# Eight of 25 node tiles turned and multiplied inside the edge loop of a graph layer

## What was changed

Tiles 0 to 7 are turned and multiplied inside the edge loop. A turn takes a step (and a bank of the ring) after slots 227, 247, ... 367, and the product one after slots 235, 255, ... 375. VectorE copies the turned tile over p_lo of the same tile and the product over agg_all, both with a predicated copy that keeps the old contents unless the edges are in the usual order; a new check ahead of the loop decides that, and a second path does these tiles behind the loop otherwise. The node stage then has 17 tiles to turn and multiply, in the old order; its products go to four banks instead of two, ScalarE copies the first five turned tiles in its first four rounds and each later one four rounds ahead of the tile's own, and the logits of the first eight tiles are made by two operations. SyncE loads five experts' weights after tiles 4, 8, 12, 16 and 20 and three after the last tile.

```diff
 NODE_TILES = 25
+IN_LOOP, NODE_AT, NODE_EVERY, PRODUCT_AFTER = 8, 227, 20, 8
 HALF_PERIOD = 4
...
+    P_HALVES = PARTS * (NT - READY)
+    HALVES = P_HALVES + KD + 1
+    steps = []
+    for j in range(NS):
+        steps.append(("slot", j))
+        if half_after(j) is not None and half_after(j) < HALVES:
+            steps.append(("half", half_after(j)))
+        for kind, at in (("turn", NODE_AT), ("product", NODE_AT + PRODUCT_AFTER)):
+            if j >= at and (j - at) % NODE_EVERY == 0 and (j - at) // NODE_EVERY < IN_LOOP:
+                steps.append((kind, (j - at) // NODE_EVERY))
+    step_at = {what: k for k, what in enumerate(steps)}
+    EXTRA = len(steps) - NS
+
+    def closed_before(t):
+
+        at = step_at["turn", t]
+        seeded = max(k for k in range(at) if steps[k][0] == "slot") - FIRST_SEED_AHEAD
+        return max(j for j in range(GROUP - 1, NS, GROUP) if step_at["slot", j] < seeded) + 1
+
+    LAST_OK = min(closed_before(t) - NODE_EVERY * t for t in range(IN_LOOP))
...
+                    dve.wait_ge(s_const, 14)
+                    then(dve.tensor_tensor(too_late[:, 0:IN_LOOP], base[0][:, 1:IN_LOOP + 1], last_ok[:, 0:IN_LOOP], ALU.is_gt))
+                    now()
+                    then(dve.tensor_reduce(latest[:, :], too_late[:, 0:IN_LOOP], AX.X, ALU.max))
...
+                    then(dve.tensor_tensor(unsorted[:], unsorted[:], latest[:, :], ALU.max))
+                    now()
+                    then(dve.tensor_scalar(in_order[:], unsorted[:], 0.0, None, ALU.is_equal))
...
+        def aggT_of(t):
+
+            return p_lo[:, t, :].bitcast(F32)
...
+                def keep_node(kind, t):
+
+                    full = z_bank[step_at[kind, t] % FIRST_RING]
+                    if kind == "turn":
+                        dve.wait_ge(s_node_ps, 2 * t + 1)
+                        dve.copy_predicated(aggT_of(t), in_order[:].to_broadcast([P, H]), full).then_inc(s_lo, 1)
+                    else:
+                        dve.wait_ge(s_node_ps, 2 * t + 2)
+                        dve.copy_predicated(node_sum(t), in_order[:].to_broadcast([P, D + NEXP]), full[:, 0:D + NEXP]).then_inc(s_lo, 1)
...
+                def turn_node(t):
+
+                    at = step_at["turn", t]
+                    wait_after(pe, s_lo, at - FIRST_RING)
+                    wait_after(pe, s_seed, max(j for what, j in steps[:at] if what == "slot"))
+                    for h in range(KH):
+                        ins = pe.matmul(z_bank[at % FIRST_RING][:, h * P:(h + 1) * P], agg_all[:, t, h * P:(h + 1) * P], ident[:],
+                                        start=(h == 0), stop=True, is_transpose=True, skip_group_check=True)
+                    ins.then_inc(s_node_ps, 1)
+
+                def node_product(t):
+
+                    at = step_at["product", t]
+                    full = z_bank[at % FIRST_RING]
+                    if t == 0:
+                        wait_after(pe, s_lo, step_at["half", HALVES - 1])
+                    wait_after(pe, s_lo, max(at - FIRST_RING, step_at["turn", t]))
+                    for k in range(KH):
+                        pe.matmul(full[:, 0:D + NEXP], aggT_of(t)[:, k * P:(k + 1) * P], w2g[:, k, :],
+                                  start=(k == 0), stop=(k == KH - 1), skip_group_check=True)
+                    rest(full, D + NEXP).then_inc(s_node_ps, 1)
...
-                        if k + HALF_AHEAD < len(steps) and steps[k + HALF_AHEAD][0] == "half":
-                            half_product(steps[k + HALF_AHEAD][1])
+                        ahead, m = steps[k + HALF_AHEAD] if k + HALF_AHEAD < len(steps) else ("none", 0)
+                        if ahead == "half":
+                            half_product(m)
+                        if ahead == "turn":
+                            turn_node(m)
+                        if ahead == "product":
+                            node_product(m)
...
+        late_bank = [agg_ps[:, 0, :], agg_ps[:, 1, :], bank7[:], bank[2][:]]
...
+                EARLY_EXPERTS = 5
...
-                    if t % 3 == 2 and t // 3 < NEXP:
-                        load_expert(t // 3)
+                    if t % 4 == 0 and 0 < t <= 4 * EARLY_EXPERTS:
+                        load_expert(t // 4 - 1)
                 store_xt(NT - 1)
+                for e in range(EARLY_EXPERTS, NEXP):
+                    load_expert(e)
...
+                then(dve.tensor_tensor(logit[:, 0:IN_LOOP, :], agg_all[:, 0:IN_LOOP, D:D + NEXP],
+                                       rdeg[:, 0:IN_LOOP].unsqueeze(2).to_broadcast([P, IN_LOOP, NEXP]), ALU.mult))
+                now()
+                dve.tensor_tensor(logit[:, 0:IN_LOOP, :], logit[:, 0:IN_LOOP, :], x_gain[:, 0:IN_LOOP, :], ALU.add).then_inc(s_logit, IN_LOOP)
+
                 def residual(t):
-                    dve.wait_ge(s_gnn, t + 1)
-                    dve.scalar_tensor_tensor(out=logit[:, t, :], in0=agg_ps[:, t % 2, D:D + NEXP], scalar=rdeg[:, t:t + 1],
-                                             in1=x_gain[:, t, :], op0=ALU.mult, op1=ALU.add).then_inc(s_logit, 1)
+                    y = agg_all[:, t, :]
+                    if t >= IN_LOOP:
+                        y = late_bank[(t - IN_LOOP) % len(late_bank)]
+                        dve.wait_ge(s_gnn, t - IN_LOOP + 1)
+                        dve.scalar_tensor_tensor(out=logit[:, t, :], in0=y[:, D:D + NEXP], scalar=rdeg[:, t:t + 1],
+                                                 in1=x_gain[:, t, :], op0=ALU.mult, op1=ALU.add).then_inc(s_logit, 1)
                     dve.wait_ge(s_res, t + 1)
-                    dve.scalar_tensor_tensor(out=x_all[:, t, :], in0=agg_ps[:, t % 2, 0:D], scalar=rdeg[:, t:t + 1],
+                    dve.scalar_tensor_tensor(out=x_all[:, t, :], in0=y[:, 0:D], scalar=rdeg[:, t:t + 1],
                                              in1=x_all[:, t, :], op0=ALU.mult, op1=ALU.add).then_inc(s_x1, 1)
...
+                turned = 0
                 for i in range(NT + 2):
-                    if i < NT:
-                        copy_aggT(i)
+                    while turned < min(NT - IN_LOOP, max(min(len(late_bank) + 1, i + 2), i - 3)):
+                        copy_aggT(turned)
+                        turned += 1
...
-                def turn_agg(t):
-                    wait_count(pe, s_aggT, t - 1)
+                def turn_agg(r):
+                    wait_count(pe, s_aggT, r - 1)
                     for k in range(KH):
-                        ins = pe.transpose(bank[t % 2][:, k * P:(k + 1) * P], agg_all[:, t, k * P:(k + 1) * P], ident[:])
+                        ins = pe.transpose(bank[r % 2][:, k * P:(k + 1) * P], agg_all[:, IN_LOOP + r, k * P:(k + 1) * P], ident[:])
                     ins.then_inc(s_aggT_ps, 1)
 
-                def product(t):
-                    pe.wait_ge(s_aggT, t + 1)
-                    wait_count(pe, s_x1, t - 1)
+                def product(r):
+                    pe.wait_ge(s_aggT, r + 1)
+                    if r >= len(late_bank):
+                        pe.wait_ge(s_x1, IN_LOOP + r - len(late_bank) + 1)
                     for k in range(KH):
-                        ins = pe.matmul(agg_ps[:, t % 2, 0:D + NEXP], aggT[:, t % 2, k * P:(k + 1) * P], w2g[:, k, :],
+                        ins = pe.matmul(late_bank[r % len(late_bank)][:, 0:D + NEXP], aggT[:, r % 2, k * P:(k + 1) * P], w2g[:, k, :],
                                         start=(k == 0), stop=(k == KH - 1))
                     ins.then_inc(s_gnn, 1)
 
                 turn_agg(0)
                 pe.wait_ge(s_w2g, 16)
-                for i in range(1, NT + 1):
-                    if i < NT:
-                        turn_agg(i)
-                    product(i - 1)
+                for r in range(1, NT - IN_LOOP + 1):
+                    if r < NT - IN_LOOP:
+                        turn_agg(r)
+                    product(r - 1)
```

More of the change, by code:

```diff
@@ L175, in build @@
         unsorted = sb("unsorted", [P, 1], F32, edge_ctx)
+        in_order = sb("in_order", [P, 1], I32, edge_ctx)
         tsort = sb("tsort", [P, SC], F32, edge_ctx)
@@ L190, in build @@
         soonest = whole("soonest", [P, 1], F32, a_ctx)
+        last_ok = whole("last_ok", [P, 32], F32, a_ctx)
+        too_late = whole("too_late", [P, 32], F32, a_ctx)
+        latest = whole("latest", [P, 1], F32, a_ctx)
         too_short = whole("too_short", [P, 32], F32, a_ctx)
@@ L360, in build, with node_sum @@
         s_rel = [sem(f"s_rel{k}") for k in range(REL_RING)]
+        def node_sum(t):
+            return agg_all[:, t, 0:D + NEXP]
         def stay_awake(pe, n):
@@ L452, in _ @@
                     pool.memset(pad_i[0:1, k, :], -k).then_inc(s_const, 1)
+                pool.iota(last_ok[:, :], pattern=[[NODE_EVERY, 32]], base=LAST_OK, channel_multiplier=0,
+                          allow_small_or_imprecise_dtypes=True).then_inc(s_const, 1)
                 pool.memset(tile_hot[:].bitcast(F32), 0.0).then_inc(s_bc, 1)
@@ L833, in build @@
```

(53 more changed lines are left out.)

## The computation

```python
x_n = _layernorm(x)                                   # (3125, 256)
feat = concatenate([x_n[tgt], x_n[src] - x_n[tgt]])   # per edge
h = relu(feat @ W1 + b1)                              # hidden 512
msg = h @ W2 + b2                                     # 256
out = segment_sum(msg, tgt) / (deg + 1e-08)
x = x + out
# then, on layernorm(x): 8 experts (256 -> 512 -> 256, gelu), the top 2 of each node,
# weighted by a softmax of their two logits, and added to x
```

## Where the time went without the edit

| what | value |
|---|---|
| median of 3 runs | 1057.31 us (1053.04 to 1059.45) |
| the profiled execution | 1057.25 us, its span 1055.5 us |
| TensorE, VectorE, ScalarE, GpSimd busy | 85%, 61%, 61%, 57% |
| edge loop | about 105 to 748 us |
| node stage (turns and products) | about 748 to 807 us |
| granted TensorE clock, mean | 0.935 of full |

### Profiler output for the unedited kernel

The page is one execution under the profiler, slowest core; times in us unless marked ns, Lnnn a source line. Parts: engine busy times, 40 slices in busy tenths (PEclk is TensorE's granted clock), DMA queues, the critical chain, the costliest instruction groups (busy, mean ns, idle before and its releaser), DMA issues. The chain is left out here.

```text
span 1055.5 us, 16689 instructions
## 1 busy us (share of the span) xinstructions
PE 896.2 (85%) x4164; PEld 701.2 (66%) x4165; DVE 643.1 (61%) x1762; ACT 641.0 (61%) x1398; POOL 606.0 (57%) x615
## 2 busy tenths in 40 slices
PE   9974988887798887887777777877899999999997
PEld 5442766665676765665555555555788899999997
DVE  6752776666676765555655665656578744544553
ACT  4532666676666766667767776778454555555553
POOL 2346655555555655555565665562590257777775
PEclk9986999999998998888998899889999999999999
DMA  8465766666666666666666666663288234444444
GB/s 260 153 196 173 205 189 180 185 184 183 185 186 185 200 175 206 186 177 186 189 205 185 192 183 186 178 186 112 88 264 272 35 57 72 73 71 71 77 71 53
DMA packets 90975, 169.24 MB, mean 160 GB/s; under 512 B 17609, under 2 KB 56911, under 8 KB 90841
## 3 DMA queue, kind: packets, MB, share of 16 engines
q0 software_dynamic: 43696, 122.35, 43.2%
q1 hardware_dynamic: 46232, 44.79, 14.9%
q10 hardware_dynamic: 944, 0.92, 0.3%
HBM read 146.98 MB, written 21.43 MB: 160 GB/s over the span
## 5 line engine op out<-in xcount | busy, mean ns | idle before, releaser
L997 POOL DMA_INDIRECT gath<-q_rows,idx_t x408 | 394.2, 966 | 277.4 <-ACT bank L1210 146.1
L1054 DVE SCALAR_TENSOR_TENSOR h_lo<-bank,h_hi 128x512 fp32r<-128x512 f32 x366 | 245.8, 686 | 136.9 <-ACT h_hi L1226 99.7
L1226 ACT ACTIVATE h_hi<-bank 128x512 fp32r<-128x512 f32 x366 | 215.3, 597 | 181.3 <-remote 83.2
L1368 PE MATMUL bank<-p_hi,ohT 128*128 x366 | 166.4, 455 | 131.5 <-ACT bank L1210 98.1
L1210 ACT ACTIVATE bank<-gath 128x512 f32<-128x512 f32 x366 | 219.4, 603 | 13.8 <-DVE h_lo L1054 4.3
L1368 PEld LDWEIGHTS bank<-p_hi,ohT 128*128 128x128 f32 x366 | 74.8, 204 | 190.6 <-issue 176.8
L1426 PE MATMUL agg_ps<-h_hi,oh 128*128 128x512 f32 x408 | 172.0, 422 | 5.9 <-DVE h_lo L1054 5.9
L1427 PE MATMUL agg_ps<-h_lo,oh 128*128 128x512 f32 x408 | 171.0, 419 | 0.0
L1369 PE MATMUL bank<-p_lo,ohT 128*128 x366 | 154.4, 422 | 0.0
L1989 POOL DMA_INDIRECT out<-y_out,sca_i x56 | 92.0, 1644 | 40.3 <-issue 16.2
L2093 PE MATMUL bank<-tokT,fw_now 128*128 128x128 f32 x896 | 109.3, 275 | 0.8 <-ACT tokT L2049 0.8
(11 more groups left out here) (279 smaller groups left out, 1135.7 us busy)
## 6 DMA issues: line engine op xcount, KB each, us to landing
rows_sb<-rel_blocks SPq DMA_DIRECT2D x102, 128.0 KB
fw<-in_L_ffn_W SPq DMA_DIRECT2D x16, 512.0 KB, 5.1
gath<-q_rows,idx_t POOLq DMA_INDIRECT x408
q_rows<-q_buf SPq DMA_DIRECT2D x25, 256.0 KB
out<-x_all SPq DMA_DIRECT2D x28, 128.0 KB, 4.1
x_all<-in_x SPq DMA_DIRECT2D x25, 128.0 KB, 2.7
xm_rows<-xt SPq DMA_DIRECT2D x25, 128.0 KB, 3.6
x_all<-in_x SPq DMA_DIRECT2D x2, 640.0 KB, 10.5
```

The lines of the kernel that those rows point to most:

```text
L997: pool.indirect_dma_start(out=gath[:, j % RING, :], out_offset=None, in_=q_rows[:, :], in_offset=bass.IndirectOffsetOnAxis(ap=idx_t[:, j:j ...
L1054: dve.scalar_tensor_tensor(out=h_lo[:, j % LO_RING, :], in0=z_of(slot0, j), scalar=0.0, in1=h_hi[:, j % HI_RING, :].bitcast(F32), op0=ALU. ...
L1226: actv.activation(h_hi[:, j % HI_RING, :], z_of(slot0, j), ACT.Relu).then_inc(s_hi, 1)
L1368: pe.matmul(z, w, p_hi[:, tile, :], start=False, stop=True, skip_group_check=True)
```

## Forecast, written ahead of the run

Gathers were taken to bound the edge loop and TensorE the node stage before; 1057.3 - 10.2 (node stage) + 1 (top-two steps) + 2.5 (loop and checks) = 1050.6, put at 1049.5 us as the loop might hide its part; range 1043 to 1056.

## On the chip

Run time went up by 0.87%.

| | before | changed |
|---|---|---|
| median of 18 runs each | 1054.35 us (1050.84 to 1060.89) | 1063.7 us (1059.94 to 1072.14) |
| ratio, 95% interval | | 1.0087 (1.0064 to 1.011) |
| profiled execution, its span | 1057.25, 1055.5 us | 1067.73, 1066.0 us |
| last sum of the edge loop starts | 745.9 us | 750.8 us |
| residuals of tile 0, tile 8, tile 24 start | 752.03, 770.30, 806.74 | 757.42, 775.01, 814.89 |

The kernel is 0.9% slower, about 9.2 us. The two traces differ by 10.5 us: 4.9 up to the last sum, 0.5 from there to the first residual, 2.8 over the 25 residuals (57.5 against 54.7), 2.4 from the last residual to the tokens.

A forecast was written before the change was run, and what follows sets the result against it.

The forecast's parts named there:

- That TensorE sets the node stage's pace in the kernel before: Node stage before: TensorE busy 54.6 of 55 us, 25 residuals starting from 752.0 to 806.7, 2.28 us a tile.
- That the first eight residuals go at GpSimd's 1.66 us a tile and tile 8 is reached 14 us on: Node stage's start: first eight residuals wait for GpSimd, 0.935 + 0.728 = 1.66 us a tile; tile 8 done near 766.
- That TensorE runs on at 2.28 us a tile from tile 8 and the stage ends 30.5 us later: Node stage from tile 8: 13 turns and products at 2.28 us end at 796, last residual starts about 796.5.
- the four banks as a lead for TensorE: Node stage: four products stand ready when tile 8 is done near 766; the fifth needs tile 8's bank back.
- TensorE's pauses were taken as free: Node stage: the sum has no term for TensorE idling or a lower clock; products stay at 2.28 us a tile.
- That VectorE's work just fits: Node stage: VectorE's 40 us of work fits in just under the time until the last residual at about 796.5.
- VectorE's top-two steps: Last tiles of the node stage: these steps crowd there, and 1 us is taken off the gain for them.
- That the loop nearly hides the steps, at 2.5 us with the check of the edge order: Edge loop, paced by gathers: 2 us charged for the 16 steps, 0.5 us for the added checks ahead of it.
- The strongest way to the other side: Edge loop: a stalled bank ring delays seeds and gathers, about 1.6 us for each of eight products, plus predicated copies: 1059 us.

## Looking back

### Why the prediction was wrong

The forecast was 1049.5 us, faster by about 8 us; measured was 1.0087 (1.0064 to 1.011) of the kernel before, 1063.7 us. The main cause: taking eight tiles' work from TensorE shortened the node stage by nothing, because the stage was then paced by waits between the engines. Its 25 residuals (VectorE's sums of product and x, one for each tile) start over 57.5 us and not 54.7, where 44.5 were forecast, and TensorE's half clock adds 2.4 us behind it. In all the part behind the edge loop takes 5.6 us more in the trace. The other 3.6 us, by subtraction, lie ahead of that, and their cause is not shown.

- **That TensorE sets the node stage's pace in the kernel before** was right: it is busy 54.6 of 55 us there.
- **That the first eight residuals go at GpSimd's 1.66 us a tile and tile 8 is reached 14 us on** failed: it took 17.6 us, so the first eight gave only 0.7 us of the 18.3 they took before. GpSimd is the pacer, but the constants that it makes ahead of tile 4's bias hold it for 2.0 us, and its bias multiply takes 1.21 us and not 0.92 when the residual beside it reads the product from SBUF. With the constants made ahead of tile 20's bias, and the two edits of the next bullets made too, the first eight took 15.8 us. The rate was taken from rows in which the residual read PSUM. The Trainium skill ("SBUF — State Buffer", "SBUF: two separate sides") says that a VectorE operation with two SBUF inputs and a GpSimd operation that reads SBUF exclude each other on a shared port, and that the one that starts first has it. The traces agree in direction: a bias that started 0.06 us behind the residual took 0.29 us more, less than the 0.42 us that the residual still ran; and where the bias was ahead by 0.07 us, it kept its 0.92 us and the residual took 0.68 and not 0.48.
- **That TensorE runs on at 2.28 us a tile from tile 8 and the stage ends 30.5 us later** failed, and most: it took 39.9 us. With ScalarE's square root and normalising put before its copy of a turned (transposed) tile, and nothing else changed, that stretch took 34.9 us and the kernel 5.1 us less, 5.8 us less behind the loop in the trace. So the largest single cause is a ring: residual frees a bank, TensorE multiplies and then turns, ScalarE copies and only then takes the root, VectorE waits for the root. Two tiles go round it in 4.8 us on average. I had counted the four banks as a lead for TensorE and did not follow ScalarE's order of work.
- **TensorE's pauses were taken as free**, and that failed too. TensorE idled 11.6 us for the fifth product's bank and 4.3 us before the ranking of the tokens. After the first the granted clock was 0.50, the 1.2 GHz level, and the next product took 3.78 us and not 1.95. After the second the ranking's two products took 1.70 and 1.54 us and not 0.83 each, and the 32 dummy matmuls behind them 9.2 us and not 7.8. With dummy matmuls in both pauses the clock stayed at 1.00, the stretch after tile 8 was 1.9 us shorter, the one behind the last residual 28.0 us and not 30.5, and the kernel took 3.7 us less, with an uncertainty as large; the traced part behind the loop is 4.9 us shorter. The Trainium skill ("TensorE: Matmul & The Clock Gate", "What's actually happening") says that the throttled state is the default and activity releases it; these rows agree.
- **That VectorE's work just fits** was off too. With root and normalising before the copy, dummy matmuls in both pauses and the constants later, TensorE had finished the last product at 793.8 us, and VectorE, busy 4.3 of the 4.5 us between, began the last residual only at 798.3: its top-two steps crowd the last rounds. The residuals then started over 50.6 us, still 6.1 more than forecast, of which the dummy matmuls, which overran, held up the fifth product by 1.6. The forecast gave VectorE's top-two steps 1 us.
- **That the loop nearly hides the steps, at 2.5 us with the check of the edge order** was near in size. With the loop's steps and the check, and the node stage of before, the kernel took 3.8 us more (ratio 1.0036, 1.0013 to 1.0059). But that the steps cost it is not shown: with the steps empty the ratio was 1.0027, with the check alone and no steps 1.0030, each with an interval from 1.0001 to over 1.005. The check's chain is 0.4 us longer in the trace. Where the other 2 or 3 us come from, or whether they are there, is open.
- **The strongest way to the other side** was put in the loop, eight products blocking the bank ring at 1.6 us each, at 1059 us. The side came out, but not by this way: all that the loop part cost was 3.8 us, and the ratio with empty steps (1.0027) can't be told from that with full ones (1.0036).

With these three repairs (root and normalising before the copy, dummy matmuls, later constants) the kernel stood at 0.9996 (0.9966 to 1.0026) of the kernel before: the part behind the loop was then 3.0 us shorter than before in the trace, and by subtraction 2.6 us were lost ahead of it.

### What to carry to other kernels

When the engine that sets a stage's pace is relieved, draw the next bound from the order of work in every queue, and not from each engine's busy time: a wait in one in-order queue holds up what stands behind it, and several banks of lead are worth nothing if one queue ties producer to consumer. Look also at what the old pacer hid: a block of constants, a pause that lowers the clock, an operand that moves from PSUM to SBUF beside a busy GpSimd. A trace of one execution can't tell a few microseconds of a loop paced by gathers: here its end moved between 740.2 and 750.8 us among five kernels with the same steps in it, while the part behind it took 309.2 to 309.7 us in four kernels with the same node stage. So read such a change stage by stage, each from its own start.

### What the runs showed of the hardware

- A GpSimd multiply of 128x256 values that started 0.06 us behind a VectorE operation with both inputs in SBUF took 1.21 us, and 0.92 us behind the same one with one input in PSUM. Where the multiply started first, by 0.07 us, it took 0.92 us and VectorE's operation 0.68 us and not 0.48.
- After an idle time of 4.3 us TensorE was granted half its clock (0.52 from 820 to 825 us); with root before copy, dummy matmuls and later constants it idled 2.6 us before the same product, and the clock stayed at 1.00.
- A predicated copy of 128x512 values from PSUM to SBUF took 0.72 to 0.74 us on VectorE, one of 128x264 0.44 to 0.45 us.
